# A new order for TensorE inside a group of four samples, with the last sum copied in halves and the last store split at row 64

## The chip, the cores and the metric

One core of one Trainium2 chip. The metric is device time in microseconds (us) of one execution of the whole program. Single precision throughout; the masks are int32.

## What is computed

The reference, cut to its core (B = 32 samples, S = 32 positions, D = 512 features; 16 weight sets of 32x32):

```python
sign = 2 * mask - 1                                   # mask: 32 x 512 x 512 int32
out0 = einsum('bsi,oi->bso', x, W) + b                # linear part
diff = einsum('bsi,bio->bso', x, sign)                # signed part, one mask for each sample
x = x + out0 + diff * coeff[:, None, None]            # layer 0 with its residual
Wc = weights[condition]                               # 32 x 32 x 32, gathered by sample
x = x + einsum('bct,bcd->bdt', x, Wc)                 # layer 1 with its residual
```

## The kernel before

**Tiling.** Samples go in 8 groups of four (`BG` = 4). One sample's mask is 1 MB of int32 and lands in one of 8 slots of `raw` (`mask_landed`); the last sample's mask comes as two halves (`half_landed`). The kernel makes `wT`, which is W transposed with the identity added, and `xT`, which is x transposed, at the start. For sample j of group g TensorE does three things:

- `linear(g, j)` (L350): four matmuls, t = 0 to 3, each with 128 partitions of contraction and 32 output rows. Number t takes the 32 columns of the array that end in PSUM partitions 32t to 32t+31 of the bank `acc[:, j]`. I call such a fourth of the array a strip; the four matmuls of a sample use strips 0, 1, 2 and 3, and they sum a quarter of the contraction each.
- `signed(g, j)` (L355): four matmuls on top of these in the same bank, with `sgn`, which is the mask times 2c minus c (c is the sample's coefficient). They wait for the conversion (`signs`). The semaphore `acc_done` is counted up by the fourth matmul, on strip 3.
- `second(g, j)` (L361): one matmul of 512 columns from `x1`, the copy of the bank `acc[:, j]`, into rows 32j to 32j+31 of `mix[:, g]`. It sums the four quarters and applies the sample's 32x32 matrix at once. It uses strip j alone. Between, L382 is a matmul of one column and full width (128 output rows) into `gat`, which gives the factors of the bias.

A profile shows every matmul as two records, each with its own weight load, since the program's single-precision matmul is done in two halves (I call them passes).

**Order of TensorE** (L369 to L388, a loop over two groups a turn): for j = 0 to 3 `linear`, `signed`; then `gat`; then `second` of samples 0, 1 and 2, which count up `mix_done`; then, after the wait for the copy of sample 3, `second` of sample 3, which counts it up again. From j = 2 on, `signed` also waits for `x1_ready`, which orders it behind ScalarE's part in the last conversions.

**The other engines.** ScalarE copies every finished bank of `acc` to `x1` (`evacuate`, L221; semaphore `x1_ready`) and, at the end, converts a quarter of each of the last two masks (`convert_slice`, L226). VectorE converts the masks (`convert`, L277) in the order of the samples and, after the first conversion of the next group, waits for both counts of `mix_done` and writes `y` (`finish`, L283). The last group's `finish` is done for rows 0 to 95 and then for rows 96 to 127. GpSimd copies x and the gathered matrices of a group to where TensorE reads them (`x_now`, `w2_now`, semaphore `staged`). SyncE's queue issues all loads of masks (number b after `acc_done` of sample b - 8), then the stores of `y` group by group, and the last group's as 96 and 32 rows.

**Start.** VectorE clears `cw`; ScalarE copies three of the four pieces of `xT` out of PSUM and VectorE the fourth (L268 and L269).

Of the kernel before, what the change touches and what calls it, by code (L numbers as in the profile page):

```python
# [11 lines left out]
P = 128  # L12


def cond_resid_kernel(
# [26 lines left out]
    LAST = G - 1  # L42
    GAP = P // NCOND
# [8 lines left out]
    with ExitStack() as ctx:  # L52
# [67 lines left out]
        xT_dve = sem("xT_dve")  # L120

        staged = sem("staged")

        signs = sem("signs")
        acc_done = sem("acc_done")

# [10 lines left out]
        @block.sync  # L137
        def _(sp):
            sp.dma_start(w_in, w_v).then_inc(w_landed, 16)
            for n in range(2):  # L140
                sp.dma_start(x_in[:, n, :], x_v[n, :, :]).then_inc(x_landed[n], 16)
            for b in range(B - 1):
                if b >= SLOTS:

                    sp.wait_ge(acc_done, b - SLOTS + 1)
                sp.dma_start(raw[:, b % SLOTS, :], mask_v[b, :, :]).then_inc(mask_landed[b % SLOTS], 16)
            sp.wait_ge(acc_done, B - SLOTS)
            for n in range(2):
                lo = 2 * D * n
                sp.dma_start(raw[:, SLOTS - 1, lo:lo + 2 * D], mask_v[B - 1, :, lo:lo + 2 * D])\  # L150
                    .then_inc(half_landed[n], 16)

            for g in range(LAST):
                sp.wait_ge(y_ready, g + 1)
                sp.dma_start(out_v[g, :, :], y[:, g, :]).then_inc(stored, 16)
            sp.wait_ge(y_ready, G)
            sp.dma_start(out_v[LAST, 0:P - S, :], y[0:P - S, LAST, :]).then_inc(last_stored, 16)
            sp.wait_ge(y_ready, G + 1)
            sp.dma_start(out_v[LAST, P - S:P, :], y[P - S:P, LAST, :]).then_inc(last_stored, 16)
            sp.wait_ge(last_stored, 32)  # L160
            sp.wait_ge(stored, 16 * LAST)

        @block.gpsimd
        def _(pool):
            nc.gpsimd.iota(kq[:, :], [[0, 1]], base=0, channel_multiplier=1,
                           allow_small_or_imprecise_dtypes=True)
            nc.gpsimd.memset(ones[:, :], 1.0)
            nc.gpsimd.memset(ident[:, :], 0.0).then_inc(ident_zero, 1)
# [16 lines left out]
            for g in range(G):  # L185
                if g == 0:
                    pool.wait_ge(xT_act, 2)
                elif g == G // 2:
                    pool.wait_ge(xT_act, 3)
                    pool.wait_ge(xT_dve, 1)  # L190
                if g >= 2:

                    pool.wait_ge(mix_done, 2 * g - 2)
# [3 lines left out]
                if g >= 2:  # L197

                    pool.wait_ge(y_ready, g - 1)
# [4 lines left out]
        def _(act):  # L204
# [12 lines left out]
            copy_x(1, 0, acc[:, 0:2, :])  # L217
            act.wait_ge(bias_done, 1)
            nc.scalar.activation(bias_all[:, :], gat[:, 0, :], ACT.Copy).then_inc(bias_ready, 1)

            def evacuate(b):  # L221

                act.wait_ge(acc_done, b + 1)
                return nc.scalar.activation(x1[:, b % SLOTS, :], acc[:, b % BG, :], ACT.Copy)  # L224

            def convert_slice(b, t):  # L226
                lo = D * t
                return nc.scalar.activation(sgn[:, b % SLOTS, lo:lo + D], raw[:, b % SLOTS, lo:lo + D], ACT.Identity,
                                            bias=minus_c[:, b:b + 1], scale=twice_c[:, b:b + 1])

            for b in range(B - 4):
                evacuate(b).then_inc(x1_ready, 1)
            evacuate(B - 4)
            act.wait_ge(mask_landed[SLOTS - 2], 16 * (B // SLOTS))
            convert_slice(B - 2, T - 1).then_inc(x1_ready, 1)
            evacuate(B - 3)
            act.wait_ge(half_landed[0], 16)
            convert_slice(B - 1, 1).then_inc(x1_ready, 1)
            evacuate(B - 2).then_inc(x1_ready, 1)
            evacuate(B - 1).then_inc(x1_ready, 1)  # L240

        @block.vector
        def _(dve):
            nc.vector.memset(cw, 0.0).then_inc(cw_zero, 1)
# [9 lines left out]

# [13 lines left out]
            dve.wait_ge(xtr_done, 2 * T)  # L268
            nc.vector.tensor_copy(xT[:, 2:T, D:2 * D], acc[:, 2:T, :]).then_inc(xT_dve, 1)  # L269
# [16 lines left out]

            dve.wait_ge(coeff_ready, 2)
            for b in range(B - 1):
                dve.wait_ge(mask_landed[b % SLOTS], 16 * (b // SLOTS) + 16)
                convert(b, 0, T if b < B - 2 else T - 1).then_inc(signs, 1)  # L290
                if b == BG:
                    dve.wait_ge(bias_ready, 1)
# [4 lines left out]
            convert(B - 1, 0, 1)  # L297
# [3 lines left out]
            finish(LAST, 0, P - S)  # L301
            dve.wait_ge(mix_done, 2 * G)
            finish(LAST, P - S, P)

        @block.tensor
        def _(pe):
# [54 lines left out]
            def second(g, j):  # L361
                return nc.tensor.matmul(mix[S * j:S * j + S, g, :], w2_now[:, g, C * j:C * j + C],  # L362
                                        x1[:, BG * g + j, :], start=True, stop=True)


            pe.wait_ge(xT_act, 3)
            pe.wait_ge(xT_dve, 1)
            pe.wait_ge(bias_ready, 1)
            with nc.Fori(0, B, SLOTS, engines=bass.OrderedEngineSet([pe.engine]), hint_back_edge=True) as turn:  # L369
                for g in range(2):  # L370
# [3 lines left out]
                    for j in range(BG):  # L374
                        linear(g, j)
                        if j >= 2:

                            pe.wait_ge(x1_ready, turn + (first + j - 1))
                        pe.wait_ge(signs, turn + (first + j + 1))
                        signed(g, j)  # L380
                    pe.wait_ge(staged, turn + (first + BG))
                    nc.tensor.matmul(gat[:, g, 0:1], w2_now[0:C, g, :], ones[0:C, 0:1], start=True, stop=True)  # L382
                    pe.wait_ge(x1_ready, turn + (first + BG - 1))
                    for j in range(BG - 1):
                        last = second(g, j)
                    last.then_inc(mix_done, 1)
                    pe.wait_ge(x1_ready, turn + (first + BG))
                    second(g, BG - 1).then_inc(mix_done, 1)  # L388
# [21 lines left out]
```

## Time and profile before

| what | value |
|---|---|
| median of 3 runs | 100.33 us (100.08 to 100.39) |
| the profiled execution | 99.79 us |
| its span from first to last instruction | 97.9 us, so 1.9 us lie around it |
| TensorE busy (matmuls) | 85.3 us, 87% |
| VectorE, ScalarE, GpSimd busy | 55.4, 25.5, 20.9 us |
| the queue of SyncE, share of the 16 DMA engines' time | 96.4% |
| bytes moved | 38.88 MB, mean 397 GB/s |

The mean granted TensorE clock is 0.979 of full speed. Times in the profile count from the start of the span. A line such as L357 is the line of the kernel as printed above. Both TensorE (by busy time) and the DMA queue (by its share) look full in this page; the busy share of a matmul engine includes overlap of four matmuls on the four strips, so it is not a measure of how near the engine is to its limit.

### The profile page before, as it was taken

The numbers are of one execution on the slowest core, as the hardware profiler recorded it, in microseconds if no ns is written. First come the engines' busy times: TensorE is split into PE (matmuls) and PEld (weight loads), VectorE is DVE, ScalarE is ACT, GpSimd is POOL, SyncE is SP. The second block draws the span as 40 slices with busy tenths as digits, with TensorE's granted clock in tenths as the row PEclk, the third lists the DMA queues.
The fourth block names the chain that finished last, engine by engine and source line by source line (L and its number), as shares of the span: only waits on it lengthen the run. The fifth ranks groups of instructions, "written<-read, shape, count | busy, mean of one in ns | idle before, by whom it ended". The sixth has DMA issues, their size and how long they took to land.

```text
span 97.9 us, 1561 instructions
## 1 busy us (share of the span) xinstructions
PE 85.3 (87%) x648; PEld 35.8 (37%) x648; DVE 55.4 (57%) x54; ACT 25.5 (26%) x39; POOL 20.9 (21%) x27
## 2 busy tenths in 40 slices
PE   0069999985999999999999999999979987999850
PEld 0068983102224353453435245344214411432200
DVE  3020825089952990895297377566558555856350
ACT  0500184001322242132224304222321222229310
POOL 6921020009502500600250061025002500000000
PEclk9999999859999999999999999999999999999998
DMA  2999999999999999999999999999999999999963
GB/s 34 388 416 425 425 422 415 419 422 422 425 425 422 425 419 415 422 419 429 425 419 422 422 422 419 419 429 425 425 412 425 422 412 425 425 412 396 404 232 111
DMA packets 6391, 38.88 MB, mean 397 GB/s; under 512 B 741, under 2 KB 741, under 8 KB 2038
## 3 DMA queue, kind: packets, MB, share of 16 engines
q1 hardware_dynamic: 6352, 38.80, 96.4%
q10 hardware_dynamic: 38, 0.07, 0.2%
q14 instruction: 1, 0.01, 0.0%
HBM read 36.77 MB, written 2.10 MB: 397 GB/s over the span
## 4 chain that ended last, share of the span: by engine, by line
PE 48%; DMA 38%; DVE 9%; issue 2%; SPq 0%
DMA raw<-in_mask_Bx4096x_ik_dram 33%; PE acc L357 16%; PE acc L352 14%; DMA x<-in_L_cond_W_dram 5%; PE mix L362 5%; PE acc L312 4%; PE mix L344 4%; DVE sgn L280 3%; DVE wT L265 2%; PE acc L321 2%; DVE y L284 2%; PE gat L382 1%; PE gat L340 1%; DVE w L273 1%; PE gat L317 1%
## 5 line engine op out<-in xcount | busy, mean ns | idle before, releaser
L280 DVE TENSOR_SCALAR sgn<-raw,twice_c,minus_c 128x2048 f32<-128x2048 int32 (+3 forms) x33 | 41.8, 1300 | 10.8 <-DMA raw<-in_mask_Bx4096x_ik_dram 10.8
L357 PE MATMUL acc<-sgn,x_now 128*32 128x512 f32 x256 | 39.9, 596 | 3.2 <-DVE sgn L280 3.1
L352 PE MATMUL acc<-wT,x_now 128*32 128x512 f32 x256 | 42.1, 608 | 0.0
L224 ACT ACTIVATE x<-acc 128x512 f32<-128x512 f32 x32 | 19.1, 597 | 54.8 <-PE acc L357 54.8
L357 PEld LDWEIGHTS acc<-sgn,x_now 128*32 128x32 f32 x256 | 10.4, 109 | 22.8 <-DVE sgn L280 14.6
L352 PEld LDWEIGHTS acc<-wT,x_now 128*32 128x32 f32 x256 | 12.2, 111 | 16.8 <-issue 14.6
L194 POOL COPY x_now<-xT 128x512 f32<-128x512 f32 x8 | 5.9, 739 | 44.6 <-PE mix L362 38.7
L284 DVE SCALAR_TENSOR_TENSOR y<-bias_all,gat,mix 128x512 f32<-128x512 f32 (+2 forms) x9 | 6.8, 754 | 14.9 <-PE mix L362 14.8
L362 PE MATMUL mix<-x,w_now 128*32 128x512 f32 x64 | 12.1, 605 | 0.0
L200 POOL COPY w_now<-w 128x128 f32<-128x128 f32 x8 | 10.2, 1270 | 8.4 <-DVE w L273 7.3
L312 PE MATMUL acc<-ident,x 128*128 128x128 f32 x16 | 3.7, 420 | 5.7 <-DMA x<-in_L_cond_W_dram 5.7
L312 PEld LDWEIGHTS acc<-ident,x 128*128 128x128 f32 x16 | 3.3, 224 | 5.7 <-issue 5.7
L382 PEld LDWEIGHTS gat<-ones,w_now 32*128 32x128 f32 x16 | 2.3, 182 | 6.7 <-issue 6.7
L273 DVE STREAM_TRANSPOSE w<-mix 128x512 f32<-128x512 f32 x2 | 1.9, 1030 | 3.4 <-PE mix L344 3.4
L344 PE MATMUL mix<-x,onehot 128*128 128x512 f32 x4 | 3.7, 1054 | 0.0
L362 PEld LDWEIGHTS mix<-x,w_now 128*32 128x32 f32 x64 | 2.3, 108 | 2.6 <-ACT x L224 2.5
L213 ACT ACTIVATE xT<-mix 128x1024 f32<-128x1024 f32 x1 | 1.0, 1027 | 8.1 <-PE mix L321 8.1
L382 PE MATMUL gat<-ones,w_now 32*128 32x1 f32 x16 | 3.0, 256 | 0.0
L246 DVE TENSOR_SCALAR wrap<-cond_row 1x32 f32<-1x32 int32 x1 | 0.2, 170 | 4.7 <-DMA bias_row<-in_L_cond_b_dram 4.7
L269 DVE COPY xT<-acc 128x1024 f32<-128x1024 f32 x1 | 1.2, 1224 | 2.4 <-PE acc L321 2.4
L265 DVE TENSOR_TENSOR wT<-acc,sgn 128x1024 f32<-128x1024 f32 x2 | 2.3, 1214 | 0.0
L321 PE MATMUL acc<-ident,sgn 128*128 128x128 f32 x16 | 2.2, 289 | 0.2 <-DVE wT L265 0.2
(32 smaller groups left out, 24.0 us busy)
## 6 DMA issues: line engine op xcount, KB each, us to landing
raw<-in_mask_Bx4096x_ik_dram SPq DMA_DIRECT2D x31, 1024.0 KB, 14.2
sgn<-in_x_dram SPq DMA_DIRECT2D x2, 1024.0 KB, 8.3
out_dram<-y SPq DMA_DIRECT2D x7, 256.0 KB, 17.2
x<-in_L_cond_W_dram SPq DMA_DIRECT2D x1, 1024.0 KB, 4.9
raw<-in_mask_Bx4096x_ik_dram SPq DMA_DIRECT2D x2, 512.0 KB, 16.6
out_dram<-y SPq DMA_DIRECT2D x1, 192.0 KB, 2.1
x<-in_L_cond_weights_dram ACTq DMA_DIRECT2D x1, 64.0 KB, 5.9
out_dram<-y SPq DMA_DIRECT2D x1, 64.0 KB, 2.0
```

The lines of the kernel that those rows point to most:

```text
L194: nc.gpsimd.tensor_copy(x_now[:, g % 2, :, :], xT[:, :, P * g:P * g + P]).then_inc(staged, BG // 2)
L200: nc.gpsimd.tensor_copy(w2_now[:, g % 2, :].rearrange("p (b d) -> p b d", b=BG), w2[:, BG * g:BG * g + BG, :]).then_inc(staged, BG // 2)
L224: return nc.scalar.activation(x1[:, b % SLOTS, :], acc[:, b % BG, :], ACT.Copy)
L265: nc.vector.tensor_tensor(wT[:, t:t + 2, :], acc[:, t:t + 2, :], ones_w.rearrange("p (t o) -> p t o", t=T)[:, t:t + 2, :], ALU.add)\
L280: return nc.vector.tensor_scalar(sgn[:, b % SLOTS, lo:hi], raw[:, b % SLOTS, lo:hi], twice_c[:, b:b + 1], minus_c[:, b:b + 1], ALU.mult, A ...
L284: nc.vector.scalar_tensor_tensor(y[p0:p1, g, :], bias_all[p0:p1, :], gat[p0:p1, g % 2, 0:1], mix[p0:p1, g % 2, :], ALU.mult, ALU.add).then ...
L312: last = nc.tensor.transpose(acc[:, t, :].rearrange("p (a q) -> p q a", q=T)[:, q, :], w_in[:, q, :].rearrange("p (a t) -> p t a", t=T)[:, ...
L344: last = nc.tensor.matmul(mix[:, n, :], onehot[:, :, :].rearrange("n t b -> n (t b)"), cw.rearrange("n (c d) -> n d c", c=C)[:, n * NCOND: ...
L352: nc.tensor.matmul(acc[S * t:S * t + S, j, :], x_now[:, g, t, S * j:S * j + S], wT[:, t, :], start=True, stop=False)
L357: last = nc.tensor.matmul(acc[S * t:S * t + S, j, :], x_now[:, g, t, S * j:S * j + S], sgn[:, BG * g + j, D * t:D * t + D], start=False, s ...
L362: return nc.tensor.matmul(mix[S * j:S * j + S, g, :], w2_now[:, g, C * j:C * j + C], x1[:, BG * g + j, :], start=True, stop=True)
L382: nc.tensor.matmul(gat[:, g, 0:1], w2_now[0:C, g, :], ones[0:C, 0:1], start=True, stop=True)
```

## The change

The order of TensorE within a group becomes: `linear`, `signed` of samples 0 and 1; `linear` of 2 and of 3; `signed` of 2; `gat`; `second` of 0 and 1, which count up `mix_done`; `signed` of 3; `second` of 2; `second` of 3 in two halves of 256 columns, the last of which counts up `mix_done`. ScalarE copies the bank of sample 3 of every group as two halves of 256 columns. ScalarE converts nothing any more: VectorE converts the whole mask of sample 30 and both halves of that of sample 31. `finish` and the store of the last group are split at row 64. At the start GpSimd instead of VectorE clears `cw`, and ScalarE instead of VectorE makes the fourth copy of `xT`. GpSimd's copies for group g wait for `finish` of group g - 2 ahead of both, where the first waited for `mix_done`.

```diff
-            sp.dma_start(out_v[LAST, 0:P - S, :], y[0:P - S, LAST, :]).then_inc(last_stored, 16)
+            sp.dma_start(out_v[LAST, 0:P // 2, :], y[0:P // 2, LAST, :]).then_inc(last_stored, 16)
             sp.wait_ge(y_ready, G + 1)
-            sp.dma_start(out_v[LAST, P - S:P, :], y[P - S:P, LAST, :]).then_inc(last_stored, 16)
+            sp.dma_start(out_v[LAST, P // 2:P, :], y[P // 2:P, LAST, :]).then_inc(last_stored, 16)
...
+            nc.gpsimd.memset(cw, 0.0).then_inc(cw_zero, 1)
             nc.gpsimd.memset(ident[:, :], 0.0).then_inc(ident_zero, 1)
...
                 if g >= 2:
-                    pool.wait_ge(mix_done, 2 * g - 2)
+                    pool.wait_ge(y_ready, g - 1)
                 nc.gpsimd.tensor_copy(x_now[:, g % 2, :, :], xT[:, :, P * g:P * g + P]).then_inc(staged, BG // 2)
...
+            copy_x(1, 2, acc[:, 2:T, :])
...
+            def evacuate(b, lo, hi):
                 act.wait_ge(acc_done, b + 1)
+                return nc.scalar.activation(x1[:, b % SLOTS, lo:hi], acc[:, b % BG, lo:hi], ACT.Copy)
+
+            for b in range(0, B, BG):
+                evacuate(b, 0, D)
+                evacuate(b + 1, 0, D).then_inc(x1_ready, 1)
+                evacuate(b + 2, 0, D).then_inc(x1_ready, 1)
+                evacuate(b + 3, 0, HALF).then_inc(x1_ready, 1)
+                evacuate(b + 3, HALF, D).then_inc(x1_ready, 1)
...
-            nc.vector.memset(cw, 0.0).then_inc(cw_zero, 1)
...
-            dve.wait_ge(xtr_done, 2 * T)
-            nc.vector.tensor_copy(xT[:, 2:T, D:2 * D], acc[:, 2:T, :]).then_inc(xT_dve, 1)
...
-                convert(b, 0, T if b < B - 2 else T - 1).then_inc(signs, 1)
+                convert(b, 0, T).then_inc(signs, 1)
...
-            convert(B - 1, 0, 1)
+            convert(B - 1, 0, 2)
             dve.wait_ge(half_landed[1], 16)
             convert(B - 1, 2, T).then_inc(signs, 1)
             dve.wait_ge(mix_done, 2 * G - 1)
-            finish(LAST, 0, P - S)
+            finish(LAST, 0, P // 2)
             dve.wait_ge(mix_done, 2 * G)
-            finish(LAST, P - S, P)
+            finish(LAST, P // 2, P)
...
                     pe.wait_ge(staged, turn + (first + BG // 2))
-                    for j in range(BG):
+                    for j in range(2):
                         linear(g, j)
-                        if j >= 2:
-
-                            pe.wait_ge(x1_ready, turn + (first + j - 1))
                         pe.wait_ge(signs, turn + (first + j + 1))
                         signed(g, j)
+                    linear(g, 2)
+                    linear(g, 3)
+                    pe.wait_ge(signs, turn + (first + 3))
+                    signed(g, 2)
                     pe.wait_ge(staged, turn + (first + BG))
                     nc.tensor.matmul(gat[:, g, 0:1], w2_now[0:C, g, :], ones[0:C, 0:1], start=True, stop=True)
-                    pe.wait_ge(x1_ready, turn + (first + BG - 1))
-                    for j in range(BG - 1):
-                        last = second(g, j)
-                    last.then_inc(mix_done, 1)
-                    pe.wait_ge(x1_ready, turn + (first + BG))
-                    second(g, BG - 1).then_inc(mix_done, 1)
+                    pe.wait_ge(x1_ready, turn + (first + 1))
+                    second(g, 0, 0, D)
+                    second(g, 1, 0, D).then_inc(mix_done, 1)
+                    pe.wait_ge(signs, turn + (first + 4))
+                    signed(g, 3)
+                    pe.wait_ge(x1_ready, turn + (first + 2))
+                    second(g, 2, 0, D)
+                    pe.wait_ge(x1_ready, turn + (first + 3))
+                    second(g, 3, 0, HALF)
+                    pe.wait_ge(x1_ready, turn + (first + 4))
+                    second(g, 3, HALF, D).then_inc(mix_done, 1)
```

TensorE, from the `linear` of sample 2 to the first `linear` of the next group, before (`w2_now` holds the gathered matrices, L357 is `signed`, L352 `linear`, L362 `second`):

```order
L352 MATMUL acc<-wT,x_now 32x512 x4
L379 REGISTER_ALU [waits x1_ready]
L357 MATMUL acc<-sgn,x_now 32x512 [waits signs]
L357 MATMUL acc<-sgn,x_now 32x512 x3
L352 MATMUL acc<-wT,x_now 32x512 x4
L379 REGISTER_ALU [waits x1_ready]
L357 MATMUL acc<-sgn,x_now 32x512 [waits signs]
L357 MATMUL acc<-sgn,x_now 32x512 x3
L382 MATMUL gat<-ones,w2_now 128x1 [waits staged]
L362 MATMUL mix<-x1,w2_now 32x512 [waits x1_ready]
L362 MATMUL mix<-x1,w2_now 32x512 x2
L362 MATMUL mix<-x1,w2_now 32x512 [waits x1_ready]
```

The same stretch of the changed kernel (L340 is `signed`, L335 `linear`, L345 `second`, L365 the matmul into `gat`):

```order
L335 MATMUL acc<-wT,x_now 32x512 x8
L362 REGISTER_ALU
L340 MATMUL acc<-sgn,x_now 32x512 [waits signs]
L340 MATMUL acc<-sgn,x_now 32x512 x3
L364 REGISTER_ALU
L365 MATMUL gat<-ones,w2_now 128x1 [waits staged]
L345 MATMUL mix<-x1,w2_now 32x512 [waits x1_ready]
L345 MATMUL mix<-x1,w2_now 32x512
L340 MATMUL acc<-sgn,x_now 32x512 [waits signs]
L340 MATMUL acc<-sgn,x_now 32x512 x3
L345 MATMUL mix<-x1,w2_now 32x512 [waits x1_ready]
L345 MATMUL mix<-x1,w2_now 32x256 [waits x1_ready] x2
```

What moved: the matmul into `gat` and the first two `second` now stand ahead of the last `signed` of the group, where they stood behind it; the last `second` is two of half the columns.

## Rows read from the trace of the kernel before

**Rows 1.** The page's second part: GB/s moved in 40 equal slices of the span.

```profile
GB/s 34 388 416 425 425 422 415 419 422 422 425 425 422 425 419 415 422 419 429 425 419 422 422 422 419 419 429 425 425 412 425 422 412 425 425 412 396 404 232 111
```

**Rows 2.** Timeline of VectorE; columns: start, us, engine, line, operation, count, idle before.

```profile
31.09 0.75 DVE L284 SCALAR_TENSOR_TENSOR y<-bias_all,gat,mix 128x512 f32<-128x512 f32 x1 [2.83 <-PE mix L362]
...
70.66 1.34 DVE L280 TENSOR_SCALAR sgn<-raw,twice_c,minus_c 128x2048 f32<-128x2048 int32 x1 [1.14 <-DMA raw<-in_mask_Bx4096x_ik_dram]
73.15 1.35 DVE L280 TENSOR_SCALAR sgn<-raw,twice_c,minus_c 128x2048 f32<-128x2048 int32 x1 [1.15 <-DMA raw<-in_mask_Bx4096x_ik_dram]
...
88.10 1.08 DVE L280 TENSOR_SCALAR sgn<-raw,twice_c,minus_c 128x1536 f32<-128x1536 int32 x1 [1.15 <-DMA raw<-in_mask_Bx4096x_ik_dram]
...
90.62 0.81 DVE L280 TENSOR_SCALAR sgn<-raw,twice_c,minus_c 128x1024 f32<-128x1024 int32 x1 [0.70 <-DMA raw<-in_mask_Bx4096x_ik_dram]
```

**Rows 3.** Timeline of TensorE's matmuls, first group's end and second's start (two answers).

```profile
28.17 1.04 PE L357 MATMUL acc<-sgn,x_now 128*32 128x512 f32 x8
...
29.14 0.38 PE L382 MATMUL gat<-ones,w_now 32*128 32x1 f32 x2
29.45 1.10 PE L362 MATMUL mix<-x,w_now 128*32 128x512 f32 x7
30.33 0.60 PE L352 MATMUL acc<-wT,x_now 128*32 128x512 f32 x3
30.38 0.59 PE L362 MATMUL mix<-x,w_now 128*32 128x512 f32 x1
...
31.19 0.61 PE L357 MATMUL acc<-sgn,x_now 128*32 128x512 f32 x3
31.24 0.59 PE L352 MATMUL acc<-wT,x_now 128*32 128x512 f32 x1
```

**Rows 4.** Timeline of ScalarE: copies of samples 3, 7, 27 and 31.

```profile
29.28 0.60 ACT L224 ACTIVATE x<-acc 128x512 f32<-128x512 f32 x1 [1.12 <-PE acc L357]
...
37.88 0.60 ACT L224 ACTIVATE x<-acc 128x512 f32<-128x512 f32 x1 [1.12 <-PE acc L357]
...
83.16 0.60 ACT L224 ACTIVATE x<-acc 128x512 f32<-128x512 f32 x1 [1.90 <-PE acc L357]
...
92.62 0.60 ACT L224 ACTIVATE x<-acc 128x512 f32<-128x512 f32 x1 [1.66 <-PE acc L357]
```

**Rows 5.** Chain of waits: start, us, the piece of the last mask's load.

```profile
73.56 17.04 DMA raw<-in_mask_Bx4096x_ik_dram
```

**Rows 6.** Timeline of the start: the steps that change engines, and a clearing on GpSimd.

```profile
1.02 0.91 DVE L244 MEMSET x<- 128x1024 f32 x1 [1.02 <-PEq L400]
...
1.64 1.80 POOL L174 MEMSET sgn<- 128x2048 f32 x1
...
14.26 1.02 ACT L213 ACTIVATE xT<-acc 128x1024 f32<-128x1024 f32 x1 [0.34 <-PE acc L321]
...
15.23 1.22 DVE L269 COPY xT<-acc 128x1024 f32<-128x1024 f32 x1 [2.36 <-PE acc L321]
```

**Rows 7.** The page's fifth part: lengths of ScalarE's copies; then ScalarE's timeline, back to back.

```profile
L224 ACT ACTIVATE x<-acc 128x512 f32<-128x512 f32 x32 | 19.1, 597 | 54.8 <-PE acc L357 54.8
...
L213 ACT ACTIVATE xT<-mix 128x1024 f32<-128x1024 f32 x1 | 1.0, 1027 | 8.1 <-PE mix L321 8.1
...
88.10 0.81 ACT L228 ACTIVATE sgn<-raw,minus_c,twice_c 128x512 f32<-128x512 int32 x1 [0.89 <-DMA raw<-in_mask_Bx4096x_ik_dram]
...
88.82 0.58 ACT L224 ACTIVATE x<-acc 128x512 f32<-128x512 f32 x1
```

**Rows 8.** Timeline of the tail, all engines (from three answers).

```profile
91.49 1.06 PE L357 MATMUL acc<-sgn,x_now 128*32 128x512 f32 x8 [0.33 <-DVE sgn L280]
...
93.91 1.55 DVE L284 SCALAR_TENSOR_TENSOR y<-bias_all,gat,mix 96x512 f32<-96x512 f32 x2 [2.48 <-PE mix L362]
...
95.49 0.32 SPq L159 DMA_DIRECT2D out_dram<-y  x1
```

**Rows 9.** One stretch of the tail: length, five engines' busy time, clock, DMA share, GB/s.

```profile
94.60:95.60 1.00, 0.00 (x0) 0.00 (x0) 0.83 (x2) 0.00 (x0) 0.00 (x0) 1.00 0.05 14
```

More of the change, by code:

```diff
@@ L42, in cond_resid_kernel @@
     LAST = G - 1
+    HALF = D // 2
     GAP = P // NCOND
@@ L119, in cond_resid_kernel @@
         xT_act = sem("xT_act")
-        xT_dve = sem("xT_dve")
         staged = sem("staged")
@@ L188, in _ @@
                 elif g == G // 2:
-                    pool.wait_ge(xT_act, 3)
-                    pool.wait_ge(xT_dve, 1)
+                    pool.wait_ge(xT_act, 4)
                 if g >= 2:
-                    pool.wait_ge(mix_done, 2 * g - 2)
+                    pool.wait_ge(y_ready, g - 1)
                 nc.gpsimd.tensor_copy(x_now[:, g % 2, :, :], xT[:, :, P * g:P * g + P]).then_inc(staged, BG // 2)
@@ L196, in _ @@
                     pool.wait_ge(w2_turned, 2)
-                if g >= 2:
-                    pool.wait_ge(y_ready, g - 1)
                 nc.gpsimd.tensor_copy(w2_now[:, g % 2, :].rearrange("p (b d) -> p b d", b=BG),
@@ L217, in _ @@
             copy_x(1, 0, acc[:, 0:2, :])
+            copy_x(1, 2, acc[:, 2:T, :])
             act.wait_ge(bias_done, 1)
             nc.scalar.activation(bias_all[:, :], gat[:, 0, :], ACT.Copy).then_inc(bias_ready, 1)
-            def evacuate(b):
+            def evacuate(b, lo, hi):
                 act.wait_ge(acc_done, b + 1)
[L224 to L240, printed above, removed]
+                return nc.scalar.activation(x1[:, b % SLOTS, lo:hi], acc[:, b % BG, lo:hi], ACT.Copy)
[5 more added lines that the diff above has]
+                evacuate(b + 3, HALF, D).then_inc(x1_ready, 1)
         @block.vector
         def _(dve):
-            nc.vector.memset(cw, 0.0).then_inc(cw_zero, 1)
             dve.wait_ge(small_landed, 48)
@@ L289, in _ @@
                 dve.wait_ge(mask_landed[b % SLOTS], 16 * (b // SLOTS) + 16)
-                convert(b, 0, T if b < B - 2 else T - 1).then_inc(signs, 1)
-                if b == BG:
-                    dve.wait_ge(bias_ready, 1)
+                convert(b, 0, T).then_inc(signs, 1)
                 if b % BG == 0 and b > 0:
@@ L359, in signed, with second @@
                 last.then_inc(acc_done, 1)
[L361 to L367, printed above, removed]
+            def second(g, j, lo, hi):
+                return nc.tensor.matmul(mix[S * j:S * j + S, g, lo:hi], w2_now[:, g, C * j:C * j + C],
+                                        x1[:, BG * g + j, lo:hi], start=True, stop=True)
+            pe.wait_ge(xT_act, 4)
             pe.wait_ge(bias_ready, 1)
```

## The prediction

> **What bounds the kernel now.** I read the busy table first, then the slices, then the timelines of VectorE, ScalarE and TensorE side by side, and last the tail. The slices show the load queue at 412 to 429 GB/s from the fourth slice on, until the last masks have landed [rows 1]; no order of TensorE makes these bytes come faster. VectorE shows when they come, where it waits for them: masks 23, 24 and 30 arrive just before 70.66, 73.15 and 88.10 [rows 2], so a mask comes every (88.10 - 70.66) / 7 = 2.49 us and a group of four every 9.96 us. ScalarE shows how fast TensorE works when the masks are there: it copies sample 3 at 29.28 and sample 7 at 37.88 [rows 4], so a group takes TensorE 8.60 us. The kernel starts late (the first `signed` can't start before the preparation is done), works off its lag at 9.96 - 8.60 = 1.36 us a group, and has caught up with the masks well before the end. So the masks set the end now, and behind the last one stands a tail: conversion 0.81 from 90.62 [rows 2], `signed` from 91.49, both `finish` from 93.91, the last store from 95.49, end of the span 97.9 [rows 8].
>
> The number to watch is therefore the time of a group. Call e the moment at which the last pass of the last `signed` of a group gives its strip free. For group 0 it is 28.17 + 0.86 = 29.03 [rows 3]; 0.86 is a `linear` or `signed` of four matmuls, 31.19 - 30.33 on the same strips [rows 3]. For the last group e is 91.49 + 0.86 = 92.35. That is as early as the masks allow. A kernel with e at 29.03 in group 0 and 8.60 a group would be ready at 89.23: 3.1 us of slack in seven groups.
>
> **How the 8.60 come about.** The strips run apart: at 31.19 three matmuls of `signed` start on strips 0 to 2, while strip 3 takes its last pass of `linear` only at 31.24, and before that ended `second` of sample 3, whose second pass started at 30.38 [rows 3]. So strip 3 is the long one. From e: the copy starts 0.25 later (29.28 - 29.03) and takes 0.60 [rows 4], 0.07 to the first pass (30.38 - 0.43 = 29.95), two passes 0.86, then eight fours, 6.86 to 6.88: 8.64 to 8.66, where the rows say 8.60. `gat` (from 29.14) and the first three `second` (from 29.45) cost nothing, because they lie in the time that strip 3 waits for the copy.
>
> **The change, part by part.**
>
> *Order within the group.* Cover goes. `gat` and `second` of 0 and 1 now stand between the `signed` of sample 2 and that of sample 3. Call f the end of `signed` of sample 2. `gat` starts 0.11 after such an end and lets the next start 0.31 later [rows 3]: 0.42. Then `second` of 0 and 1 hold strips 0 and 1 for two passes, 0.86, with strips 2 and 3 free. `signed` of 3 needs all four strips; its matmuls on strips 0 and 1 can start only at f + 1.28 and give them free at f + 2.14. `acc_done` is counted by the fourth matmul, on strip 3. I take it that it counts only when the three issued before it are done too; the copy of the whole bank is right only then. So e = f + 2.14, where without the insertion it would be f + 0.86.
>
> *Halved copy.* From e: copy of the first half starts at 0.25. A copy of 1024 columns takes 1.027 and one of 512 takes 0.597 [rows 7], so 256 take 0.597 - 0.215 = 0.38 by the same slope; bounds 0.30 and 0.60. First half ready at 0.63, its two passes of 0.215 from 0.70 to 1.13. Copies back to back overlap by 0.09 (88.10 + 0.81 against 88.82 [rows 7]), so the second half is ready at 0.92, before strip 3 is free. Its passes end at 1.56, where they ended at 1.78 before (0.25 + 0.60 + 0.07 + 0.86): 0.22 better. `second` of 2 runs on strip 2 beside this. The next `linear` follows on strip 3 at once.
>
> *Sum of a group.* 1.56 + seven fours 6.00 + 0.42 + 1.72 = 9.70. The same way of adding was 0.04 too long before, so 9.66. That is 1.06 more than 8.60.
>
> *Group 0.* Up to its seventh four nothing changes, so f = 28.17 (where `signed` of 3 started), and e = 28.17 + 2.14 = 30.31. Seven groups on: 30.31 + 7 x 9.66 = 97.93. The masks would allow 92.35. The bound is now TensorE's order, and `signed` of sample 31 ends 97.93 - 92.35 = 5.58 us later. A group of 9.66 works off only 0.30 of the lag, so TensorE is never without a mask.
>
> *Other queues.* VectorE's `finish` waits for the last half of `second`: about e + 1.84 (1.56, and 0.28 from the end of the pass 30.81 to 31.09 [rows 2, 3]), and the next conversion, 1.35 long and started some 0.67 later, is ready at e + 3.9, while strip 3 wants it at 1.56 + 3 x 0.86 = e + 4.1: hidden. SyncE issues the last mask after sample 23, at about 78.9 instead of 73.5; that load took 17.04 us in the queue [rows 5] and arrived at 90.6, so 11.7 are left where one mask takes 2.49: the loads don't run dry. GpSimd's copies wait one `finish` longer but are needed a group later: nothing. VectorE's whole conversion of mask 30 and half of mask 31 (1.35 and 0.81 from 88.10, to 90.26) would fit before 90.62 and are hidden anyway when TensorE is behind.
>
> *Start.* The clearing of `cw` took 0.91 on VectorE from 1.02; GpSimd clears twice as much in 1.80 [rows 6], so 0.90 from about 1.04. The fourth copy of `xT` ran 15.23 to 16.45; on ScalarE, behind the copy from 14.26, it runs 15.28 to 16.3 [rows 6]. Both nothing.
>
> *Tail.* Before, from e to the end of the span: 97.9 - 92.35 = 5.55, with VectorE doing two `finish` in a row, 93.91 to 95.46. Now rows 0 to 63 are finished and stored well before, and one `finish` of 0.75 stands there: e + 1.84 + 0.75 + 0.03, then 2.41 from the issue of the last store to the end (97.9 - 95.49): 5.03. The queue is empty by then, 14 GB/s from 94.6 to 95.6 [rows 9]; 128 KB instead of 64 add 0 to 0.15. Gain 0.52, of which 0.22 come from the halves.
>
> *Sum.* 5.58 - 0.52 = +5.06; 99.79 + 5.06 = 104.85 against the profiled execution. That one is 0.54 below the median of the runs shown, so on the median **105.4**. With the copy of a half at 0.30 it would be 0.6 less (8 times 0.08), at 0.60 some 1.7 more; the additions by 0.04 a group give 0.3. Its own range: 104.5 to 106.6.
>
> The Trainium skill ("TensorE: Matmul & The Clock Gate", "The mechanism") says that matmuls packed on parts of the array start and end in program order. The rows here disagree with the half on starts: `signed` begins at 31.19 on three strips, ahead of a pass of `linear` at 31.24. On ends no row here decides, since strip 3 was last in each four; by the rule the time is the 105.4 above, without it that of the first rival.
>
> **Rivals.**
>
> *1, faster: each strip counts for itself.* If the fourth matmul counts `acc_done` when strip 3 is done, whatever strips 0 and 1 still do, `signed` of 3 is over for the semaphore at f + 0.42 + 0.86: a group takes 9.66 - 0.86 = 8.80, e of group 0 is 29.45, and 29.45 + 7 x 8.80 = 91.05 lies before 92.35. The masks set the end again, and the tail gives 0.52: 99.3, on the median **99.8**. For it: the strips do start apart. Against it: such a count would let ScalarE read a bank that strips 0 and 1 still add to, and one count for four matmuls rests on the opposite. It decides where the group falls below (92.35 - e of group 0) / 7, with 30.31 as e 8.86 us. Chance 0.17.
>
> *2, between: the count is strip 3's, but strip 3 is held up.* The matmuls for strips 0 and 1 stand ahead in the queue; if each strip takes only a pass ahead, strip 3 starts one pass late (0.43 to 0.48). 9.28 a group, e of group 0 29.93: 94.89, +2.54 - 0.52 = +2.0, on the median **102.4**. Chance 0.12.
>
> *3, slower than the forecast:* halves of a copy or of a `second` that cost nearly what a whole one costs: over 106.6. Chance 0.05.
>
> *4, the order does less than it says*, because the masks hide it all: that needs under 8.86 us a group, so it is rival 1's place with a smaller gain; inside it.
>
> The forecast keeps 0.66. **Range**: 104.5 to 106.6 holds most of 0.66 (say 0.6); with rival 2, 0.72; for 8 in 10 it has to reach into rival 1: 99.6 to 106.6. **Signs**: a measurement of this kernel can tell about 0.3% (0.3 us). Rival 1 gains 0.5, over that in most of its cases: faster 0.13, same 0.05, slower 0.82.
>
> **What would show it.** ScalarE's first half of sample 3 starts near 30.56 (rival 1: 29.7; rival 2: 30.2), and then every 9.66 us. `signed` of sample 31 ends near 98, and VectorE stops waiting for loads in the middle of the run. Matmuls of `signed` start earlier on two strips than on the others. ScalarE's half copies take 0.38. The last `finish` starts some 1.84 after e and the end comes 5.0 after it. I am wrong if ScalarE's distance is under 8.9, or if VectorE's waits for the loads stay as they were.

## The result and the profile after

The change makes the kernel slower: 106.98 us median (105.75 to 107.08) against 100.31 us, a ratio of 1.0639 with an interval of [1.0581, 1.0697]. The forecast was 105.4 us and slower, by the mechanism named; the range ended at 106.6, so the time lies outside of it, 1.6 us above the forecast. In the experiments below the ratio leaves out executions more than 1.5% above the fastest of the same kernel, the median does not.

The page of the changed kernel, the chain of waits by engine and line:

```profile
PE 82%; DVE 5%; DMA 5%; ACT 3%; issue 2%
PE acc L340 28%; PE acc L335 27%; PE mix L345 14%; DMA x<-in_L_cond_W_dram 5%; PE mix L327 3%; PE acc L295 3%; ACT x L220 3%; PE gat L365 2%; DVE wT L251 2%; PE acc L304 2%; DVE sgn L264 1%; PE gat L323 1%; DVE w L257 1%; DVE y L268 1%; PE gat L300 0%
```

Loads of masks are gone from the chain: TensorE's matmuls make up 82% of it, and the 5% of DMA is a load of the start. ScalarE's timeline of the changed kernel, its copies of sample 3 of the first three groups and of the last (columns: start, us, engine, line, operation, count, idle before):

```profile
31.84 0.66 ACT L220 ACTIVATE x<-acc 128x256 f32<-128x256 f32 x2 [1.55 <-PE acc L340]
...
41.56 0.66 ACT L220 ACTIVATE x<-acc 128x256 f32<-128x256 f32 x2 [1.59 <-PE acc L340]
...
51.30 0.66 ACT L220 ACTIVATE x<-acc 128x256 f32<-128x256 f32 x2 [1.57 <-PE acc L340]
...
99.98 0.66 ACT L220 ACTIVATE x<-acc 128x256 f32<-128x256 f32 x2 [1.59 <-PE acc L340]
```

Against 29.28 and 37.88 [rows 4] a group now takes 9.72 us, and (99.98 - 31.84) / 7 = 9.73 us over the whole run. The last copy starts 7.36 us later than the 92.62 of before. Now the end of group 0 in TensorE's timeline, where each sample's four matmuls are eight records:

```profile
28.58 1.03 PE L340 MATMUL acc<-sgn,x_now 128*32 128x512 f32 x8
29.54 0.38 PE L365 MATMUL gat<-ones,w_now 32*128 32x1 f32 x2
29.85 0.62 PE L345 MATMUL mix<-x,w_now 128*32 128x512 f32 x2
29.88 0.62 PE L340 MATMUL acc<-sgn,x_now 128*32 128x512 f32 x2
30.30 0.60 PE L345 MATMUL mix<-x,w_now 128*32 128x512 f32 x2
30.33 1.00 PE L340 MATMUL acc<-sgn,x_now 128*32 128x512 f32 x4
30.76 0.59 PE L345 MATMUL mix<-x,w_now 128*32 128x512 f32 x1
31.16 0.60 PE L340 MATMUL acc<-sgn,x_now 128*32 128x512 f32 x2
31.19 0.59 PE L345 MATMUL mix<-x,w_now 128*32 128x512 f32 x1
32.28 0.62 PE L345 MATMUL mix<-x,w_now 128*32 128x256 f32 x2 [0.50 <-ACT x L220]
```

This is the picture to learn to read. `signed` of sample 2 gives its strips free at 28.58 + 0.86 = 29.44. `gat` follows at 29.54. At 29.85 `second` of 0 and 1 start, on strips 0 and 1, and at 29.88 two matmuls of `signed` of sample 3 start beside them: those on the free strips 2 and 3. Their second passes start at 30.33 and, at 0.43 a pass, give strips 2 and 3 free at 30.76. The two on strips 0 and 1 come to their second passes only at 31.16 and give the strips free at 31.59. `acc_done` is counted by the matmul on strip 3, but ScalarE starts its copy at 31.84, 0.25 after strips 0 and 1 are done, not 0.25 after strip 3. `second` of sample 2 starts on strip 2 at that same 30.76, before `signed` of sample 3 is over on strips 0 and 1, although it stands behind it in the program. The rows name no strip; that two matmuls run ahead because two strips are free is borne out by experiment 4, where it is three.

The last `finish` of the changed kernel, in VectorE's timeline:

```profile
101.50 0.77 DVE L268 SCALAR_TENSOR_TENSOR y<-bias_all,gat,mix 64x512 f32<-64x512 f32 x1 [1.67 <-PE mix L345]
```

### The profile page after: what moved, and what is told of

It reads as the page before. It is cut to its first block, busy times and chain, and to the rows that moved or that the text cites. A ratio compares the mean times of both kernels' runs of the same rounds, so it can differ in the third digit from the quotient of the medians.

```text
span 105.1 us, 1591 instructions
## 1 busy us (share of the span) xinstructions
PE 88.7 (84%) x664; PEld 35.3 (34%) x664; DVE 54.4 (52%) x52; ACT 25.5 (24%) x46; POOL 27.3 (26%) x28
## 4 chain that ended last, share of the span: by engine, by line
PE 82%; DVE 5%; DMA 5%; ACT 3%; issue 2%
PE acc L340 28%; PE acc L335 27%; PE mix L345 14%; DMA x<-in_L_cond_W_dram 5%; PE mix L327 3%; PE acc L295 3%; ACT x L220 3%; PE gat L365 2%; DVE wT L251 2%; PE acc L304 2%; DVE sgn L264 1%; PE gat L323 1%; DVE w L257 1%; DVE y L268 1%; PE gat L300 0%
## 5 line engine op out<-in xcount | busy, mean ns | idle before, releaser
L340 PE MATMUL acc<-sgn,x_now 128*32 128x512 f32 x256 | 45.1, 609 | 2.1 <-DVE sgn L264 2.1
L264 DVE TENSOR_SCALAR sgn<-raw,twice_c,minus_c 128x2048 f32<-128x2048 int32 (+1 forms) x33 | 43.0, 1366 | 0.0
L335 PE MATMUL acc<-wT,x_now 128*32 128x512 f32 x256 | 37.8, 608 | 0.0
L220 ACT ACTIVATE x<-acc 128x512 f32<-128x512 f32 (+1 forms) x40 | 19.6, 511 | 64.5 <-PE acc L340 64.5
L345 PE MATMUL mix<-x,w_now 128*32 128x512 f32 (+1 forms) x80 | 23.9, 514 | 4.0 <-ACT x L220 4.0
L192 POOL COPY x_now<-xT 128x512 f32<-128x512 f32 x8 | 11.8, 1476 | 47.9 <-DVE y L268 43.3
L268 DVE SCALAR_TENSOR_TENSOR y<-bias_all,gat,mix 128x512 f32<-128x512 f32 (+1 forms) x9 | 6.8, 754 | 31.8 <-PE mix L345 31.8
L340 PEld LDWEIGHTS acc<-sgn,x_now 128*32 128x32 f32 x256 | 10.8, 111 | 19.9 <-issue 13.2
L335 PEld LDWEIGHTS acc<-wT,x_now 128*32 128x32 f32 x256 | 10.9, 112 | 17.1 <-issue 16.1
L345 PEld LDWEIGHTS mix<-x,w_now 128*32 128x32 f32 x80 | 5.7, 108 | 12.8 <-ACT x L220 11.2
L365 PEld LDWEIGHTS gat<-ones,w_now 32*128 32x128 f32 x16 | 2.3, 182 | 6.7 <-issue 6.7
L365 PE MATMUL gat<-ones,w_now 32*128 32x1 f32 x16 | 3.0, 256 | 0.0
L304 PEld LDWEIGHTS acc<-ident,sgn 128*128 128x128 f32 x16 | 2.0, 211 | 1.0 <-issue 1.0
```

Of the source, the lines that this page charges most:

```text
L192: nc.gpsimd.tensor_copy(x_now[:, g % 2, :, :], xT[:, :, P * g:P * g + P]).then_inc(staged, BG // 2)
L220: return nc.scalar.activation(x1[:, b % SLOTS, lo:hi], acc[:, b % BG, lo:hi], ACT.Copy)
L264: return nc.vector.tensor_scalar(sgn[:, b % SLOTS, lo:hi], raw[:, b % SLOTS, lo:hi], twice_c[:, b:b + 1], minus_c[:, b:b + 1], ALU.mult, A ...
L268: nc.vector.scalar_tensor_tensor(y[p0:p1, g, :], bias_all[p0:p1, :], gat[p0:p1, g % 2, 0:1], mix[p0:p1, g % 2, :], ALU.mult, ALU.add).then ...
L304: last = nc.tensor.transpose(bank.rearrange("p (i r) -> p r i", r=T)[:, r, :], x_in[:, n, D * r:D * r + D].rearrange("p (a t) -> p t a", t ...
L335: nc.tensor.matmul(acc[S * t:S * t + S, j, :], x_now[:, g, t, S * j:S * j + S], wT[:, t, :], start=True, stop=False)
```

## The experiments

Theory: `gat` and `second` of 0 and 1, which lay in the wait for the last copy, now stand in front of the last `signed` and lengthen every group by 0.42 + 0.86 us; the masks no longer set the end. Rivals: the halved copies, the moved conversions or the new start cost the time; the two `second` or the drain for `gat` cost in another way than by strips; and for the 1.6 us that the forecast missed, the start, the clock and the last store.

**1. The old order in the changed kernel.**

```diff
-                    for j in range(2):
+                    for j in range(BG):
                         linear(g, j)
                         pe.wait_ge(signs, turn + (first + j + 1))
                         signed(g, j)
...
                     second(g, 1, 0, D).then_inc(mix_done, 1)
-                    pe.wait_ge(signs, turn + (first + 4))
-                    signed(g, 3)
```

> The changed kernel with TensorE's old order: each sample's linear and signed in turn, then gat, second of 0, 1 and 2, then the two halves of second of 3. All else of the change stays. Theory (the work put ahead of the last signed of a group is what costs): ScalarE's copy of sample 3 comes every 8.4 us instead of 9.72, the masks set the end again, and the time is 100.1 to 100.4 us, no change from before, since the two last finish run one behind the other again. Rival (the halved copies, the moved conversions or the new start cost the time): it stays at 105 to 107 us.

Measured: 100.19 us, a ratio of 1.001 [0.997, 1.005]. ScalarE's timeline, copies of samples 3 and 7:

```profile
29.32 0.66 ACT L220 ACTIVATE x<-acc 128x256 f32<-128x256 f32 x2 [1.12 <-PE acc L340]
...
37.71 0.66 ACT L220 ACTIVATE x<-acc 128x256 f32<-128x256 f32 x2 [1.12 <-PE acc L340]
```

8.39 us a group. Everything else of the change together costs nothing that this measurement can tell (0.5% at most); the order is the whole loss.

**2. The new order in the kernel before**, with the split at row 64 that its counts ask for.

```diff
+                    linear(g, 2)
+                    linear(g, 3)
...
+                    second(g, 1).then_inc(mix_done, 1)
+                    pe.wait_ge(signs, turn + (first + 4))
+                    signed(g, 3)
```

> The kernel before with the new order of TensorE alone (and the last finish and store split at row 64, which the new counts ask for); whole copies, old start, ScalarE's part of the last conversions. Theory: a group takes 9.72 + 0.22 = 9.94 us, as the whole copy is 0.22 longer on the path; signed of sample 31 ends near 99.9, time 107.4 us (up to 1.3 more if the low clock falls on the first signed). Rival (the cost lies in the halves or in the start): near 100.3 us.

Measured: 108.47 us, 1.080 [1.073, 1.088]: 1.5 us slower than the whole change, which has the halves. Copies of samples 3 and 7:

```profile
32.34 0.60 ACT L224 ACTIVATE x<-acc 128x512 f32<-128x512 f32 x1 [1.56 <-PE acc L357]
...
42.28 0.60 ACT L224 ACTIVATE x<-acc 128x512 f32<-128x512 f32 x1 [1.59 <-PE acc L357]
```

9.94 us, as worked out: 9.72 and the 0.22 that the halves save; seven groups of it are the 1.5 us. This rejects the halved copies as a cost. The time is 1.1 us over the 107.4 expected, within the 1.3 that the expectation gave to the low clock: in this profile the clock granted is 0.50 from 25 to 27 us, over a `linear` and the `signed` of sample 1, and sample 3's copy starts 1.73 later than in experiment 4 below.

**3. Only `gat` ahead.** The changed kernel, with both `second` put back behind the last `signed`.

```diff
-                    pe.wait_ge(x1_ready, turn + (first + 1))
-                    second(g, 0, 0, D)
-                    second(g, 1, 0, D).then_inc(mix_done, 1)
                     pe.wait_ge(signs, turn + (first + 4))
                     signed(g, 3)
+                    pe.wait_ge(x1_ready, turn + (first + 1))
+                    second(g, 0, 0, D)
+                    second(g, 1, 0, D).then_inc(mix_done, 1)
```

> The changed kernel with only the gat matmul ahead of the last signed; both second of 0 and 1 behind it. Theory: the two second cost 0.86 of the 1.28 us, gat 0.42: a group takes 8.86 us, the lag is worked off just at the end, 99.9 to 101.0 us. Rival (gat's drain of the array is the costly part): a group takes about 9.3 us or more, 104 us or more.

Measured: 100.88 us, 1.0044 [1.0001, 1.0088], so about 0.4% slower than before.

```profile
30.60 0.66 ACT L220 ACTIVATE x<-acc 128x256 f32<-128x256 f32 x2 [0.70 <-PE acc L340]
...
39.47 0.66 ACT L220 ACTIVATE x<-acc 128x256 f32<-128x256 f32 x2 [0.73 <-PE acc L340]
```

8.87 us a group. `gat` costs 0.48 against the 8.39 of experiment 1 (0.42 forecast), the two `second` 0.85 together. The copy of sample 3 at 30.60 gives an e of 30.35, so the masks take over at (92.35 - 30.35) / 7 = 8.86 us a group. 8.87 is right there, and the time barely moves.

**4. One `second` ahead.** As the change, but `second` of sample 1 behind the last `signed`.

```diff
                     second(g, 0, 0, D)
-                    second(g, 1, 0, D).then_inc(mix_done, 1)
                     pe.wait_ge(signs, turn + (first + 4))
                     signed(g, 3)
+                    second(g, 1, 0, D).then_inc(mix_done, 1)
```

> The changed kernel with second of 0 alone (and gat) ahead of the last signed; second of 1 behind it. Theory (strips side by side, and the fourth matmul's count waits for the slowest strip): one strip that is held costs as much as two, a group takes 9.72 us as before this edit, 106.5 to 107 us. Rival (the two second run one after the other, or each adds its own share): a group takes 9.3 us, 104 us.

Measured: 106.41 us, 1.0635 [1.0553, 1.0718], the ratio of the change itself; the four executions lie between 105.90 and 107.20, so the group's length tells more than the time. ScalarE's timeline, copies of samples 3, 7 and 31, and then the first `linear` and `signed` and the start of the last `signed` of group 0 in TensorE's:

```profile
30.61 0.66 ACT L220 ACTIVATE x<-acc 128x256 f32<-128x256 f32 x2 [1.56 <-PE acc L340]
...
40.33 0.66 ACT L220 ACTIVATE x<-acc 128x256 f32<-128x256 f32 x2 [1.59 <-PE acc L340]
...
98.69 0.66 ACT L220 ACTIVATE x<-acc 128x256 f32<-128x256 f32 x2 [1.59 <-PE acc L340]
```
```profile
19.82 1.94 PE L335 MATMUL acc<-wT,x_now 128*32 128x512 f32 x8
23.02 1.06 PE L340 MATMUL acc<-sgn,x_now 128*32 128x512 f32 x8 [1.27 <-DVE sgn L264]
...
28.62 0.62 PE L345 MATMUL mix<-x,w_now 128*32 128x512 f32 x1
28.63 0.63 PE L340 MATMUL acc<-sgn,x_now 128*32 128x512 f32 x3
```

9.72 us a group with one strip held, as with two. A serial engine would have given back half. Three matmuls of `signed` start at once beside the one `second`, and still the copy waits for the fourth: one strip that is late holds the whole sample. Sample 3's copy here started at 30.61, near the 30.56 of the forecast, where the profiled execution of the change has 31.84; the TensorE rows, which run at full clock from the first `signed` on, lead to the next question.

**5. The old start in the changed kernel.** VectorE clears `cw` and makes the fourth copy of `xT` again.

```diff
-            nc.gpsimd.memset(cw, 0.0).then_inc(cw_zero, 1)
...
-            copy_x(1, 2, acc[:, 2:T, :])
...
+            nc.vector.memset(cw, 0.0).then_inc(cw_zero, 1)
...
+            nc.vector.tensor_copy(xT[:, 2:T, D:2 * D], acc[:, 2:T, :]).then_inc(xT_dve, 1)
```

> The changed kernel with the old start (VectorE clears cw and makes the fourth copy of xT). Theory (the start costs nothing, and where the stretch of low clock falls is not the start's doing): groups of 9.72 us, 105.7 to 107 us, single executions apart by about 1.3 us according to whether the low clock falls on the first signed. Rival (the new start moves the low clock onto the first signed): all executions near 105.7 us, low clock at 19 to 22 us as in the kernel before.

Measured: 105.65 us, 1.0542 [1.0475, 1.0608], with the copy of sample 3 at 30.61. Three executions took 105.52 to 105.69 and one 107.77; the profile is of one of the three. By themselves these three would fit the rival. The runs with the other combinations speak against it. In the changed kernel the low stretch lies here (stretches of TensorE: length, busy time, granted clock, DMA share, GB/s; then TensorE's timeline):

```profile
21.00:22.00 1.00, 0.00 (x0) 1.00 0.96 401
...
22.50:23.00 0.50, 0.40 (x4) 0.57 1.00 410
23.00:23.50 0.50, 0.50 (x8) 0.50 0.90 377
...
25.00:26.00 1.00, 1.00 (x8) 0.51 0.95 393
```
```profile
22.60 1.93 PE L340 MATMUL acc<-sgn,x_now 128*32 128x512 f32 x8 [2.15 <-DVE sgn L264]
24.30 1.88 PE L335 MATMUL acc<-wT,x_now 128*32 128x512 f32 x8
```

From 22.6 to 26 the clock granted is the lower of the two levels (1.2 instead of 2.4 GHz), the first `signed` and a `linear` take 1.7 us each instead of 0.86, after TensorE had stood still for 2.15 us. In the profile of the kernel before the same dip lies earlier, over the first `linear`, where TensorE has to wait for VectorE in any case:

```profile
19.00:20.00 1.00, 1.00 (x6) 0.50 1.00 418
20.00:21.00 1.00, 1.00 (x8) 0.50 0.97 401
...
22.50:23.00 0.50, 0.00 (x1) 1.00 0.92 377
```

But experiment 4 has the new start and its dip over the first `linear` too (1.94 at 19.82), and the kernel of experiment 8 below has the old start and its dip over the first `signed`. Experiment 2, with the old start, has it later still, and experiment 1, with the new start, has none at all before its last stores, though its TensorE stands still just as long before the first `signed`:

```profile
23.04 1.06 PE L340 MATMUL acc<-sgn,x_now 128*32 128x512 f32 x8 [2.15 <-DVE sgn L264]
```

So the place of the dip goes with the execution, not with either start, as far as one profile of each kernel can tell. Experiment 1 also shows that the dip cost the kernel before nothing: without it the copy of sample 3 starts at 29.32, with it at 29.28. What decides where it falls stays open. Of the four executions of the change three had a mean clock of 0.981 to 0.983 and took 106.95 to 107.08 us, and one had 0.997 and took 105.75. The mean alone does not place the dip, though: in this experiment it is 0.984 with the dip where it costs nothing.

**6. The halves alone in the kernel before.**

```diff
-            evacuate(b).then_inc(x1_ready, 1)
+            nc.scalar.activation(x1[:, b % SLOTS, 0:D // 2], acc[:, b % BG, 0:D // 2], ACT.Copy).then_inc(x1_half, BG)
+            return nc.scalar.activation(x1[:, b % SLOTS, D // 2:D], acc[:, b % BG, D // 2:D], ACT.Copy)
```

> The kernel before with only the copy and the second of each group's sample 3 done in halves. Theory (the halves shorten a group by 0.22 us and cost nothing): copies of sample 3 8.40 us apart while TensorE is behind; the end is VectorE's second finish, which waits for the first, so the time stays within 0.3% of before. Rival (halves cost): copies over 8.60 apart, time above before.

Measured: 99.79 us, 0.9967 [0.9938, 0.9997], the only kernel of this study whose interval lies below 1, and that by little.

```profile
29.46 0.38 ACT L224 ACTIVATE x<-acc 128x256 f32<-128x256 f32 x1 [1.18 <-PE acc L365]
...
37.91 0.38 ACT L224 ACTIVATE x<-acc 128x256 f32<-128x256 f32 x1 [1.18 <-PE acc L365]
...
46.40 0.38 ACT L224 ACTIVATE x<-acc 128x256 f32<-128x256 f32 x1 [1.18 <-PE acc L365]
```

A half copy takes 0.38 us, as forecast. Groups come 8.45 and 8.49 apart, 0.05 to 0.09 over the expected 8.40; the last store is issued at 95.55, not earlier than before. Why the median is a third of a microsecond lower was not settled.

**7. Only the last group changed, written out behind the loop.** The kernel before, with `gat` ahead of the last `signed` and the halves in the last group only.

```diff
-            with nc.Fori(0, B, SLOTS, engines=bass.OrderedEngineSet([pe.engine]), hint_back_edge=True) as turn:
+            with nc.Fori(0, B - SLOTS, SLOTS, engines=bass.OrderedEngineSet([pe.engine]), hint_back_edge=True) as turn:
                 for g in range(2):
+                    group(turn, g, False)
+            for g in range(2):
+                group(B - SLOTS, g, g == 1)
```

> The kernel before with the last turn of TensorE's loop written out and only the last group changed: gat ahead of the last signed, where TensorE waits for the mask, and sample 31's copy and second in halves; finish and stores in 96 and 32 rows. Theory (cover that is really idle costs nothing): groups 8.60 apart as before; signed of sample 31 starts as early as before; first finish starts 0.4 us earlier, the second right behind it, last store issued 0.4 us earlier: 99.7 to 99.9 us against 100.2. Rival (the last store or the drain for gat takes it back): no change.

Measured: 104.49 us, 1.0413 [1.0366, 1.0461]. This expectation failed. TensorE's timeline shows where:

```profile
75.62 0.59 PE L361 MATMUL acc<-sgn,x_now 128*32 128x512 f32 x1
80.47 1.07 PE L361 MATMUL acc<-sgn,x_now 128*32 128x512 f32 x3 [4.26 <-issue]
```

In the middle of the first `signed` behind the loop TensorE stops for 4.26 us, and what releases it is nothing that the program wrote. The page's part on DMA queues has three packets in a queue of instructions that the kernel before does not use:

```profile
q8 instruction: 3, 0.05, 0.2%
```

The same written-out turn without any other change:

```diff
+            for g in range(2):
+                group(B - SLOTS, g)
```

> The kernel before with the last turn of TensorE's loop written out behind it, the order and everything else unchanged. Theory (what lengthened the kernel with the changed last group was the first execution of code outside the loop, whose instructions have to be loaded while the load queue is full): TensorE stands still for some 4 us after sample 24's first matmuls, 103.7 to 105.4 us. Rival (gat ahead of the last signed or the halves caused it): 100.1 us.

Measured: 104.75 us, 1.0442 [1.0374, 1.0511], with the same gap:

```profile
76.30 0.59 PE L357 MATMUL acc<-sgn,x_now 128*32 128x512 f32 x1
81.00 0.63 PE L357 MATMUL acc<-sgn,x_now 128*32 128x512 f32 x3 [4.11 <-issue]
```

So writing the turn out costs the 4.4 to 4.7 us (104.49 against 100.12 and 104.75 against 100.02), and neither `gat` nor the halves. The stop is not all of it: behind it the clock granted is 0.50 from 83 to 85 us, and some of both is worked off again before the end. That the missing thing is instructions behind masks in full DMA engines fits both stops and was not tried by itself. The row of the queue is weak support: in experiments 2, 4 and 8, which have no such stop, the same queue has one packet.

**8. The split at row 64 alone.** The kernel before, last `finish` and store at row 64.

```diff
-            sp.dma_start(out_v[LAST, P - S:P, :], y[P - S:P, LAST, :]).then_inc(last_stored, 16)
+            sp.dma_start(out_v[LAST, P // 2:P, :], y[P // 2:P, LAST, :]).then_inc(last_stored, 16)
```

> The kernel before with only the last finish and the last store split at row 64 instead of row 96 (the first count of mix_done then stands at the second of sample 1). Theory (a last store of 64 rows takes 2.6 to 3.1 us from its issue to the end of the span, as in the kernels with the change, against 2.41 with 32 rows): the last store is issued at the same time and the time is 0.2 to 0.5 us longer. Rival (the longer stores of the changed kernel come from the idle queue ahead of them): no change.

Measured: 100.24 us, 1.002 [0.998, 1.006]: no difference that the measurement can tell, and an interval too wide to decide between the 0.2 to 0.5 us of the theory and the rival's nothing. Its profile is useful in two ways. The dip of the clock lies on its first `signed` (TensorE, then ScalarE's copies of samples 3 and 27):

```profile
22.63 1.94 PE L357 MATMUL acc<-sgn,x_now 128*32 128x512 f32 x8 [2.15 <-DVE sgn L280]
```
```profile
30.58 0.60 ACT L224 ACTIVATE x<-acc 128x512 f32<-128x512 f32 x1 [1.12 <-PE acc L357]
...
83.23 0.60 ACT L224 ACTIVATE x<-acc 128x512 f32<-128x512 f32 x1 [1.88 <-PE acc L357]
```

Sample 3 is 1.30 us later than the 29.28 of [rows 4], and sample 27 only 0.07 later than 83.16: with 8.60 us a group the slack takes the dip in. And the two last stores of 128 KB can be seen one behind the other. The stretches of the second one (length, busy time of five engines, granted clock, DMA share, GB/s):

```profile
96.75:97.00 0.25, 0.00 (x0) 0.00 (x0) 0.00 (x0) 0.00 (x0) 0.00 (x0) 1.00 0.98 238
97.00:97.25 0.25, 0.00 (x0) 0.00 (x0) 0.00 (x0) 0.00 (x0) 0.00 (x0) 1.00 1.01 221
```

In the changed kernel the last store moves as slowly (a row of SyncE's timeline, then the stretches):

```profile
102.30 0.47 SPq L157 DMA_DIRECT2D out_dram<-y  x1
```
```profile
103.50:103.75 0.25, 0.00 (x0) 0.00 (x0) 0.00 (x0) 0.00 (x0) 0.00 (x0) 1.00 0.88 213
103.75:104.00 0.25, 0.00 (x0) 0.00 (x0) 0.00 (x0) 0.00 (x0) 0.00 (x0) 1.00 0.96 213
```

I had given the additional 64 KB 0 to 0.15 us; 64 KB at 213 GB/s are 0.3. But the time from the issue of the last store to the end of the span doesn't separate the two sizes well. With 64 rows it is 2.66 here (95.54 to 98.2), 2.80 in the change, and 2.59 to 3.09 over all seven profiles. With 32 rows it is 2.41 before, and 2.25 to 2.86 over five.

**9. An attempt to beat both kernels.** The kernel before with the halves everywhere and `gat` ahead of the last `signed` only in the second group of each turn, within the loop.

```diff
+                        if g == 1 and j == BG - 1:
+                            pe.wait_ge(staged, turn + (first + BG))
+                            nc.tensor.matmul(gat[:, g, 0:1], w2_now[0:C, g, :], ones[0:C, 0:1], start=True, stop=True)
```

> The kernel before, its loop kept as it is, with the halves in every group and gat ahead of the last signed only in the second group of each turn (the last group is one of these). Stores in 96 and 32 rows. Theory: two groups take 8.40 + 8.87 us, so 8.64 each, under the 8.86 that the masks allow; in the last group gat lies in TensorE's wait for the mask; first finish starts 0.4 us earlier; last store issued 0.4 us earlier: 99.4 to 99.7 us, against 99.8 for the halves alone and 100.1 before. Rival (the gain in the last copy and finish is taken back by the last store): the same as the halves alone.

Measured: 99.86 us, 1.000 [0.996, 1.004]. The last store is issued 0.40 us earlier than with the halves alone, but both spans are 97.8:

```profile
95.15 0.33 SPq L160 DMA_DIRECT2D out_dram<-y  x1
```

So 2.65 us lie between that issue and the end of the span, where experiment 6 has 2.25. The rival expectation held: it is not better than the halves alone. The halves alone are the version I would keep, but their 0.3% is not secured: the kernel here has the same halves and comes out at 1.000.

## Why the prediction was right or wrong

**What bounds the kernel, and how.** Right. With the order put back the time is that of before (experiment 1), and with 8.87 us a group, against a computed limit of 8.86, it is nearly so (experiment 3).

**The order within the group.** Right, and the term that carries the result: 0.42 for `gat` and 0.86 for the strips. Experiments 3 and 4 price both. That the count waits for all strips was a choice without a row, at 0.66; the start of the copy at 31.84 decides it against rivals 1 and 2. Rival 2 was wrong in its other half too: two matmuls of the last `signed` start at 29.88, with no pass of delay. The rule of the Trainium skill named ahead ("TensorE: Matmul & The Clock Gate", "The mechanism") holds for the ends as the semaphore shows them, and not for the starts (29.88 for two matmuls of the last `signed` that stand behind two still held by `second`). The row of the prediction against it, 31.19 ahead of 31.24, was weaker than I took it for: at 31.24 stands only the second pass of a `linear` whose first had started before.

**The halved copy.** Right in size, 0.38 us a half and 0.22 a group by the difference of experiments 2 and the change (9.94 - 9.72). In the kernel before a group became 0.11 to 0.15 shorter with the halves (experiment 6).

**The sum of a group.** The addition gave 9.70, and I took 0.04 off because the same addition was 0.04 too long for the kernel before. The trace says 9.73. The correction was wrong by its 0.04, and the terms are another 0.03 short: 7 x 0.07 = 0.5 us.

**Group 0: the step that failed.** I wrote that up to its seventh four nothing changes. In the profiled execution the copy of sample 3 starts at 31.84 instead of 30.56, 1.28 us later, though the first `signed` starts 0.40 us earlier than before: the low clock lies on the first `signed` and the `linear` behind it and costs 1.68. The dip was in the trace of before, where it cost nothing. I read past it, because the kernel in front of me was immune to it, and the changed one had lost the slack that made it so. In experiments 4 and 5, whose profiles have the dip over the first `linear`, the copy starts at 30.61, 0.05 from the forecast. Without the 1.28 the profiled execution would stand at 105.7, inside the range. Only one execution of the change was profiled; that the two others of about 107 us have the dip in the same place is inferred from their times.

**The tail.** The shape was right (one `finish`, starting 1.77 after the strips are free; forecast 1.84). From the issue of the last store to the end it took 2.80 us instead of 2.41: 0.39 more. The forecast's gain of 0.52 became about 0.2. The slower store of 64 rows can account for 0.3 of it, but single executions of one size differ by as much (experiment 8), so how much is the size and how much chance stays open.

**The sum.** 1.28 + 0.5 + 0.39 - 0.07 = 2.1, which is the distance of the profiled execution, 106.95, from the 104.85 of the forecast. Between the medians the miss is only 1.6, because the forecast had added 0.54 for the distance of the profiled execution of before from its median, and here the two nearly agree (106.95 and 106.98). The one execution with a mean clock of 0.997, at 105.75, lies within the range.

**Start, conversions, GpSimd's waits.** Right at zero, as far as experiment 1 can tell, which keeps all of them; and with either start the copy of sample 3 stands at 30.61 (experiments 4 and 5).

## What to carry to other kernels

Work that hides in a wait is free only there. Before moving it, find the wait that it covers and ask what the engine would do with that time in its new place; here the wait for the copy stayed and its cover became 1.28 us of path, eight times. Where matmuls run side by side on strips of the array and one semaphore counts for all, count the time by strip and take the latest: a single strip that is held holds the group. And when a change uses up the slack of a pipeline, look again at everything that the old profile could afford, such as a dip of the clock or a late start; it now comes through in full.

## What the runs showed of the hardware that I had not expected

- Matmuls on free strips start ahead of earlier ones whose strips are held (29.88, where the passes of the held ones last until 31.59), while the count of the last one issued came only after all of them.
- Code of TensorE executed for the first time late in the program, a turn of its loop written out, stopped TensorE for 4.1 to 4.3 us and cost 4.4 to 4.7 us in all (experiment 7), with the load queue full.
- The last stores of 128 KB moved at 213 to 238 GB/s in the stretches shown, about half the rate of the loads in [rows 1].
- The stretch of lower clock near the start, some 3 us long, fell on different places in different profiles, at 19 to 22 us, at 22.6 to 26, in experiment 2 from about 24 to 27.5, and in experiment 1 it was absent.
